# Attention with two heads side by side in the rows of TensorE and a lag of 22 steps

**Profiler page.** The page is one execution under the profiler, slowest core; times in us unless marked ns, Lnnn a source line. Parts: engine busy times, 40 slices in busy tenths (PEclk is TensorE's granted clock), DMA queues, the critical chain, the costliest instruction groups (busy, mean ns, idle before and its releaser), DMA issues. The chain is left out here.

```text
span 3267.9 us, 42926 instructions
## 1 busy us (share of the span) xinstructions
PE 2563.5 (78%) x12543; PEld 1378.2 (42%) x12543; DVE 1938.9 (59%) x4351; ACT 1305.9 (40%) x2332; POOL 48.7 (1%) x69
## 2 busy tenths in 40 slices
PE   3188459995989758999999999995368787758796
PEld 1133236663557422334334333323235554445564
DVE  6859944444122448888878877824834469972323
ACT  2134323332331440566656656672135554412212
POOL 0000000000000002000000000000000000000000
PEclk7599779997999875899999999997689998969989
DMA  2100010000000132010111011001000000000000
GB/s 82 55 0 0 0 39 14 13 13 13 1 0 1 39 117 77 11 31 21 31 31 30 22 31 38 4 2 34 0 1 1 1 1 1 1 30 0 26 0 26
DMA packets 70599, 68.16 MB, mean 21 GB/s; under 512 B 12689, under 2 KB 68241, under 8 KB 70417
## 3 DMA queue, kind: packets, MB, share of 16 engines
q1 hardware_dynamic: 70416, 65.93, 6.8%
HBM read 48.72 MB, written 16.78 MB: 20 GB/s over the span
## 5 line engine op out<-in xcount | busy, mean ns | idle before, releaser
L1332 DVE TENSOR_REDUCE att_mx<-att_MX 128x1 f32<-128x512 f32 (+3 forms) x1280 | 706.8, 605 | 140.1 <-DVEq L1330 134.2
L1315 ACT ACTIVATE att_Pr<-att_ST 128x1024 f32<-128x1024 f32 (+3 forms) x640 | 550.8, 894 | 334.3 <-ACTq L1314 331.9
L1227 PE MATMUL att_MX<-att_K,att_Q 96*128 96x512 bf16 (+3 forms) x1280 | 469.5, 370 | 53.8 <-PEq L1224 49.9
L1196 PE MATMUL att_ST<-att_Q,att_K 99*128 99x512 bf16 (+3 forms) x1280 | 435.3, 353 | 16.1 <-PEq L1268 14.5
L1210 PE MATMUL att_OV<-att_Pr,att_Vg 128*32 128x512 f32 (+3 forms) x2560 | 301.1, 542 | 0.1
L1196 PEld LDWEIGHTS att_ST<-att_Q,att_K 99*128 99x128 bf16 x1280 | 122.4, 98 | 283.7 <-issue 232.7
L1227 PEld LDWEIGHTS att_MX<-att_K,att_Q 96*128 96x128 bf16 x1280 | 126.6, 99 | 226.2 <-issue 177.9
L712 PE MATMUL cmx_pF<-cmx_xm,cmw_Wfk 128*128 128x512 f32 x256 | 129.3, 653 | 22.5 <-PEq L710 22.5
L922 PE MATMUL ffn_pF<-ffn_fT,ffn_w1T 128*128 128x512 f32 x256 | 117.7, 616 | 17.3 <-PEq L920 17.3
L721 PE MATMUL cmx_pO<-cmw_Wfv,cmx_kf 128*128 128x256 f32 x512 | 114.6, 380 | 7.2 <-PEq L719 7.2
L1230 PE MATMUL att_MX<-att_above,identb 128*128 128x128 bf16 x512 | 119.5, 234 | 0.0
(11 more groups left out here) (331 smaller groups left out, 4049.9 us busy)
## 6 DMA issues: line engine op xcount, KB each, us to landing
qk_pieces<-qkv_piece SPq DMA_DIRECT2D x48, 256.0 KB, 2.8
att_Q<-qk_pieces SPq DMA_DIRECT2D x192, 64.0 KB, 2.2
att_K<-qk_pieces SPq DMA_DIRECT2D x192, 64.0 KB, 2.2
nrm_xin<-in_x SPq DMA_DIRECT2D x8, 512.0 KB, 3.8
cmx_xin<-in_x SPq DMA_DIRECT2D x8, 512.0 KB, 3.8
out<-x SPq DMA_DIRECT2D x8, 512.0 KB, 2.9
nrm_wmod<-in_L_wmod SPq DMA_DIRECT2D x2, 1536.0 KB, 10.0
ffw_w<-in_w SPq DMA_DIRECT2D x2, 1024.0 KB, 6.9
```

Source lines behind the costliest of these rows:

```text
L1196: mm = pe.matmul(ST[:, e % 2, hh, r0:], K[0:ROWS, eg[1], n // CT, h, n % CT * P:(n % CT + 1) * P], Q[0:ROWS, eg[1], c, h, r0:], start=True ...
L1227: mm = pe.matmul(bank[:, 0:cols], Q[0:KQ, mxg[1], c, h, rr * P:(rr + 1) * P], K[0:KQ, mxg[1], w, h, 0:cols], start=True, stop=not last)
L1315: act.activation(Pr[:, e % 4, :, r0:], ST[:, e % 2, :, r0:], ACT.Exp).then_inc(p_ready, 1)
L1332: return dve.tensor_reduce(mx[:, c % 2, h * CT + rr, w:w + 1], MX[:, (u[0] - 1) % 3, 0:cols], AX.X, ALU.max)
```

**Timings so far.**

| what | value |
|---|---|
| device time, median (range) | 3275.03 us (3269.05 to 3275.74) |
| span of the profiled execution, first to last instruction | 3267.9 us |
| PE, DVE, ACT busy in the span | 2563.5, 1938.9, 1305.9 us |
| mean granted TensorE clock | 0.885 of full speed |
| reductions of the maxima, DVE L1332 | 706.8 us over 1280 |
| exponentials, ACT L1315 | 550.8 us over 640 |
| products for the maxima and for the scores, PE L1227, L1196 | 469.5 and 435.3 us, 1280 each |
| products with the values, PE L1210 | 301.1 us over 2560 |
| six DMA issues of `att_Q` from `qk_pieces` on the sync queue, at 1905.53 us | 4.26 us |

**Task.**

```python
q, k, v = proj(wq, bq), proj(wk, bk), proj(wv, bv)      # b, 16 heads, t, 16
scores = jnp.einsum('bhqd,bhkd->bhqk', q, k) * scale
mask = jnp.triu(jnp.full((t, t), NEG, jnp.float32), k=1)
attn = jax.nn.softmax(scores + mask, axis=-1)
out = jnp.einsum('bhqk,bhkd->bhqd', attn, v)
out = out.transpose(0, 2, 1, 3).reshape(b, t, d)
```

**Modification.** The lag of the scores behind the maxima is 22 steps in place of 40, across groups: the steps are run as 8 rounds of 40 and a remainder of 24. `Q` and `K` hold two heads side by side, one in partitions 0 to 63, one in 64 to 127. A maximum is computed from three products of pieces (48 rows) in place of six, two heads in the two halves. A score is the sum of two matmuls of 51 and 48 rows in one half. The masks are added with 64 rows at a time from split copies. `ST` has four banks of one head each, `Pr` two sets of four, and each exponential covers one bank. The pieces of the maxima move from VectorE to GpSimd, and the negation goes into the reduction. Loads are 24 DMAs of 32 KB for a chunk in place of 12 of 64 KB; the first keys are issued from the scalar queue. In the diff below most of the lines taken away, which the functions above show, are left out.

```diff
+    ESTEPS = [(c, n) for c in range(NC)[::-1] for n in keys[c]]
+    MSTEPS = [(c, n) for c in range(NC)[::-1] for n in tiles[c]]
+    NS = len(ESTEPS)
+    LAG = 22
+    MAIN, REST = 3 * DA, 3 * DA
+    ENDS = {c: max(j for j, s in enumerate(ESTEPS) if s[0] == c) for c in range(NC)}
+    HEADS_AT = {c: min(j for j, s in enumerate(ESTEPS) if s[0] == c) for c in range(NC)}
+    MAX_TURN = {(ENDS[c] + 2) % NS: c for c in range(NC)}
+    OUT_TURN = {(ENDS[c] + LAG + 2) % NS: c for c in range(NC)}
...
-        Q = r.sb("Q", [P, 2, NC, GH, CH], BF16)
-        K = r.sb("K", [P, 2, NC, GH, CH], BF16)
+        Q = r.sb("Q", [P, 2, 2, NC, 2, CH], BF16)
+        K = r.sb("K", [P, 2, 2, NC, 2, CH], BF16)
         Vg = r.sb("Vg", [P, 2, TT, GH, 32])
-        Pr = r.sb("Pr", [P, 4, 2, CH])
+        Pr = r.sb("Pr", [P, 2, GH, CH])
...
-        ST = r.ps("ST", [P, 2, 2, CH])
+        ST = r.ps("ST", [P, 4, CH])
...
+        PIECES = ((0, 1, 0), (0, 1, 2)), ((1, 0, 0), (2, 1, 0))
+        LOADS = 16 * 2 * 2 * 2 * 3
+        ones_in, halves_in = r.sem("ones_in"), r.sem("halves_in")
+        def load(eng, i, a, c, which=(0, 1)):
+            for m in which:
+                for part in range(2):
+                    for half in range(2):
+                        for n, x in enumerate(PIECES[m][part]):
+                            at = 64 * half + DA * n
+                            src = qk[m, x, bass.ds(i, 1), 64 * a + 32 * half:64 * a + 32 * half + 32, c * CH:(c + 1) * CH]
+                            eng.dma_start((Q, K)[m][at:at + DA, part, a, c],
+                                          src.rearrange("a (h d) t -> d (a h) t", d=DA)).then_inc(in_q[a][c], 16)
...
+        def sp_group(sp, g, old, fresh):
+            def renew(c):
+                if fresh is not None:
                     sp.wait_ge(qk_free, 1)
                     sp.sem_inc(qk_free, -1)
+                    load(sp, fresh[0], fresh[1], c)
+            renew(3)
+            if old is not None:
+                max_rows(sp, old[1], 0)
+            renew(2)
+            max_rows(sp, g[1], 3)
+            renew(1)
+            renew(0)
+            max_rows(sp, g[1], 2)
+            max_rows(sp, g[1], 1)
...
+        def now_at(j, mxg, old):
+            return (mxg, j - LAG) if j >= LAG else (old, NS + j - LAG)
...
+            def maxima(c, n, p):
+                rr, w = n % CT, c - n // CT
+                cols = (rr + 1) * P if w == c else CH
+                if p == 0 and rr == 0 and c == NC - 1:
+                    pe.wait_ge(in_q[mxg[1]][w], LOADS)
+                    pe.sem_inc(in_q[mxg[1]][w], -LOADS)
+                for half in range(2):
+                    k = slice(64 * half, 64 * half + MAIN)
+                    pe.wait_ge(mx_free, 1)
+                    pe.sem_inc(mx_free, -1)
+                    mm = pe.matmul(MX[:, (u[0] + half) % 3, 0:cols], Q[k, 0, mxg[1], c, p, rr * P:(rr + 1) * P],
+                                   K[k, 0, mxg[1], w, p, 0:cols], start=True, stop=(w < c))
+                    if w < c:
+                        mm.then_inc(mx_done, 1)
+                if w == c:
+                    for part in range(2):
+                        for half in range(2):
+                            k = slice(64 * half, 64 * half + 64)
+                            mm = pe.matmul(MX[:, (u[0] + half) % 3, rr * P:(rr + 1) * P], pick[k, part], above2[k, part],
+                                           start=False, stop=(part == 1))
+                            if part == 1:
+                                mm.then_inc(mx_done, 1)
+                u[0] += 2
+            def scores_t(eg, e, p):
+                c, n = ESTEPS[e]
+                diag = n >= CT * c
+                r0 = (n - CT * c) * P if diag else 0
+                for part in range(2):
+                    for half in range(2):
+                        if part == 0 and not (first and e == 0 and eg is mxg):
+                            pe.wait_ge(p_ready, 1)
+                            pe.sem_inc(p_ready, -1)
+                        k = slice(64 * half, 64 * half + MAIN + (3 if part == 0 else 0))
+                        mm = pe.matmul(ST[:, 2 * p + half, r0:], K[k, part, eg[1], n // CT, p, n % CT * P:(n % CT + 1) * P],
+                                       Q[k, part, eg[1], c, p, r0:], start=(part == 0), stop=(part == 1 and not diag))
+                        if part == 1 and not diag:
+                            mm.then_inc(st_done, 1)
+                if diag:
+                    for part in range(2):
+                        for half in range(2):
+                            k = slice(64 * half, 64 * half + 64)
+                            mm = pe.matmul(ST[:, 2 * p + half, r0:r0 + P], pick[k, part], below2[k, part],
+                                           start=False, stop=(part == 1))
+                            if part == 1:
+                                mm.then_inc(st_done, 1)
...
+            for j in range(NS if mxg is not None else LAG + 2):
+                eg, e = now_at(j, mxg, old) if j < LAG or mxg is not None else (None, None)
+                if mxg is not None:
+                    maxima(*MSTEPS[j], 0)
                 if eg is not None:
+                    c = ESTEPS[e][0]
+                    if first and e == 0:
+                        pe.wait_ge(ones_in, 32)
+                    if e == 0:
+                        pe.wait_ge(vg_ready, 1)
+                        pe.sem_inc(vg_ready, -1)
+                    if e == HEADS_AT[c]:
+                        pe.wait_ge(m_in[c], 32)
+                        pe.sem_inc(m_in[c], -32)
+                    for p in range(2):
+                        scores_t(eg, e, p)
+                if mxg is not None:
+                    maxima(*MSTEPS[j], 1)
+                eg, e = before_at(j, mxg, old)
+                if eg is not None:
+                    if mxg is None and e == NS - 1:
+                        pe.wait_ge(p_ready, GH)
+                        pe.sem_inc(p_ready, -GH)
+                    pv(eg, e)
...
+                for p in range(2):
+                    for half in range(2):
                         act.wait_ge(st_done, 1)
                         act.sem_inc(st_done, -1)
-                        act.activation(Pr[:, e % 4, :, r0:], ST[:, e % 2, :, r0:], ACT.Exp).then_inc(p_ready, 1)
+                        act.activation(Pr[:, e % 2, 2 * half + p, r0:], ST[:, 2 * p + half, r0:], ACT.Exp).then_inc(p_ready, 1)
+                        if e == HEADS_AT[c] and (p, half) == (1, 0) and not (first and e == 0):
+                            act_out(act, (c + 1) % NC)
...
+                            last = maxima(c, n, p, half)
+                            if not (j == ENDS[c] and p == half == 1):
+                                last.then_inc(mx_free, 1)
+                    if j == ENDS[c]:
+                        ch.link(last)
+                        dve.sem_inc(mx_free, 1)
+                        dve.tensor_reduce(mneg[:].rearrange("p s x -> p (s x)"),
+                                          mx[:, c % 2, :, :, :, 0:c + 1].rearrange("p s h r w -> p (s h r) w"),
+                                          AX.X, ALU.max, negate=True).then_inc(mneg_ready, 1)
...
+        def pool_group(pool, fresh):
+            ch = Chain(pool, mp_steps)
+            def pieces():
+                pool.wait_ge(mneg_ready, 1)
+                pool.sem_inc(mneg_ready, -1)
+                ch.link(pool.tensor_copy(mp[:, :, 0], mneg[:]))
+                ch.link(pool.tensor_tensor(mrest[:], mneg[:], mp[:, :, 0], ALU.subtract))
+                ch.link(pool.tensor_copy(mp[:, :, 1], mrest[:]))
+                pool.tensor_tensor(mp[:, :, 2], mrest[:], mp[:, :, 1], ALU.subtract).then_inc(mp_ready, 1)
...
+                load(act, 0, 0, NC - 1, (1,))
+                act.wait_ge(masks, 2)
+                act.wait_ge(S["identb_ready"], 1)
+                for full, split in ((above, above2), (below, below2), (identb, pick)):
+                    for half in range(2):
+                        for part in range(2):
+                            act.dma_start(split[64 * half:64 * half + 64, part],
+                                          full[64 * part:64 * part + 64]).then_inc(halves_in, 16)
+                for c in range(NC - 1)[::-1]:
+                    load(act, 0, 0, c, (1,))
+                act_group(act, first=True)
```

More of the change, by code:

```diff
@@ new lines, in sp_group, with before_at, turns_at @@
+            renew(3)
[9 more added lines that the diff above has]
+            return (mxg, j - LAG) if j >= LAG else (old, NS + j - LAG)
+        def before_at(j, mxg, old):
+            return (mxg, j - LAG - 1) if j > LAG else (old, NS + j - LAG - 1)
+        def turns_at(j, mxg, old):
+            t_max = t_out = None
+            if j in MAX_TURN and (old if MAX_TURN[j] == 0 else mxg) is not None:
+                t_max = MAX_TURN[j]
+            if j in OUT_TURN and (mxg if OUT_TURN[j] == NC - 1 else old) is not None:
```

(105 more changed lines are left out.)

177 lines of the change are left out of this document (68 added, 109 removed).

**Estimate beforehand.** Mixed rounds were taken at 105 us, with three engines close and TensorE largest at 102. Maxima alone 57, start 8, mixed steps 782 and remainder 48 give 895 us of attention, 100 less than before: 3175 us, from 3125 to 3235.

**Outcome.** Run time went down by 0.77%.

The changed kernel takes 3246.10 us (median of 4 runs, 3243.69 to 3250.03), against 3272.53 us for the kernel before in the same runs (3269.05 to 3275.74): a ratio of 0.9923, 95% interval 0.9909 to 0.9937. It is faster by 26 us; 3175 us were forecast, with a range from 3125 to 3235.

The account below looks back on a forecast made before the run.

Parts of the forecast that it names:

- The lag removes what overlaps nothing: Ends of attention: 18 of 40 non-overlapping steps go; maxima alone 57 us, start 8, remainder of scores 48.
- The halves run at once: TensorE products: two heads side by side with 48 rows each halve the maxima's 30 us a round; scores keep their cost.
- The forecast's other side: Halves do not overlap: scores cost twice, 148 us a round, about 3500 us; chance of slower 0.11.
- TensorE needs 102 us a round: Mixed rounds of attention: TensorE's work comes to 102 us, from 117 us a round before.
- With three engines this close I take 105 us a round.: Mixed rounds: TensorE 102 us, VectorE 91 and about 5, ScalarE about 88; 298 steps at 105 us a round, 782 us.
- VectorE needs 91 us and 5 for outputs: Mixed rounds: VectorE needs 91 us, the length of a round of maxima alone, and about 5 for outputs.
- ScalarE at 88 us a round: Mixed rounds: exponentials go from 1022 ns for two heads to two times 597, about 88 us a round.

**Why the prediction was right in its direction and wrong in its size.**

In what follows a round is the 40 steps of one group of heads, a full step is one without masks, and a bank is one of the three PSUM banks that take the products for the maxima until VectorE has reduced them. Stages are those of the profiled executions.

The main cause of what was measured: attention got shorter by 30 us, because 18 of the 40 steps of lag no longer stand at each end (34 us less with maxima alone, 35 us less with scores alone), against 31 us more in the middle, which has 18 more steps, and 7.5 us more at the start. (The kernel as a whole gained 26 us by the medians.) The steps in the middle hardly got shorter, 2.84 us in place of 2.91, because a full one is a loop over three banks and not TensorE's work: with a product for the maxima the fourth on three banks, it waits for the reduction of the step's first bank, and the products with the values, 1.00 us in one block, wait behind it. With the banks cut to two and all work the same, a full step rose from 2.67 to 3.27 us; with the reductions halved it fell to 2.41 us. For the 12 full steps of a round that have no output's turn this loop is shown. In the other 28 steps the same kind of wait is argued, not shown: halving the reductions took 7.5 us from a round of 112.4, and 4.2 of them from these 12.

Point by point:

- **The lag removes what overlaps nothing.** Right. Maxima alone were forecast at 57 us and took 58.7, the end at 48 us and took 52.3, the start 8 us more and took 7.5 us more.
- **The halves run at once.** Right. Eight products for the scores take 1.04 us; with both heads put in the same half they took 1.89 us, and a full step 3.7 us at the full clock. The forecast's other side, about 3500 us, needed this to fail.
- **TensorE needs 102 us a round.** Not contradicted. When the reductions were halved, which leaves TensorE its work, a round took 104.9 us; the need is no more than that.
- **"With three engines this close I take 105 us a round."** This is the step that failed. The rounds average 113.6 us (846.7 us for 298 steps), and 298 steps at 8.6 us a round too little are 64 us of the 71 us missed. The forecast added up what each engine needs and took the largest with a small margin. But VectorE's 96 us and TensorE's 102 us can only lie over each other if there are banks to hold what one has made and the other has not yet taken. The old order gave one product for the maxima at a time; side by side takes two banks of three at once. In the second pair of each step only one is free, the pair falls apart (0.65 us for two in place of 0.39), and the halving that the sum counted on is had for one pair of two.
- **VectorE needs 91 us and 5 for outputs.** As a sum of work this is not contradicted: leaving the outputs out took 4.0 us from each round. The kernel before pays for them as well, so they explain little of the difference: a step with this turn takes 4.2 us on average before and 4.5 us after, four times a round.
- **ScalarE at 88 us a round.** Right as a sum (86.5 us of exponentials a round), and no limit in the middle: exponentials of half the columns left a full step at 2.67 us.

The Trainium skill names both sides of this. "TensorEngine Tiling (Array Packing)", section "Performance Considerations", under "PSUM Bottleneck", has it that tiling "speeds up TensorE but not PSUM evacuation". By that rule the trace agrees: VectorE's four reductions take 2.48 us in both kernels, of a full step of 2.90 us before and 2.67 us after. The same page, in "Gotcha 1: PSUM Pressure", says that different row tiles write to different banks. The two products of a pair do so here, and with two banks in place of three the kernel took 3467.26 us.

What stays open: how the steps with masks would fit together best. A lag of 20 has masks in both lines in 4 steps of 40 in place of 6, and gave longer rounds (114.0 us against 112.4); a lag of 24, with 8 such steps, was not tried, and no run took the steps with masks apart. Four banks for the maxima were not tried, since the scores have four, the output one and the maxima three.

**What to carry to other kernels.**

When a product gets cheaper by running beside another, count the banks that it now takes at the same moment, and follow one bank round: product, wait, reduction, wait, next product. If that loop, with the longest block that stands in the same queue, is longer than each engine's sum, the loop is the step and the saving on the engine is lost. A shorter lag between two overlapped lines of work pays at both ends and can be summed from the rows; a forecast for the overlapped middle needs one step drawn in order of time, not three sums.

**What the runs showed of the hardware.**

- A product over 48 rows and 512 columns takes as long as one over 99 rows (0.39 us each), and a change between the two heights costs 0.10 us each time: 0.32 us from product to product in place of 0.22. The kernel before, only given 48 rows for its maxima, took 3554.93 us in place of 3270.87; some 167 us of this are longer rounds at the full clock, and most of the rest is a lower clock. The Trainium skill, in "TensorEngine Tiling (Array Packing)", "Tiling Modes", says that changing the tiling mode drains TensorE. The wait of 0.10 us at each change fits that; no run shows the drain itself.
- With products in one half of the rows at a time, TensorE was busy all of 274 us and was granted 0.50 of the full clock (1.2 GHz) for all of them; in the changed kernel, with the two halves side by side, it was busy 569.49 of 600 us at 0.98. Being busy did not keep the clock there. That was one execution, but it does not stand alone: the kernel before with 48 rows for its maxima had TensorE busy 115.60 of 116 us at 0.52, and the kernel before, with maxima alone, 23.88 of 25 us at 0.50. What lowered the clock is open.
- Half a block of the products with the values (256 of 512 columns, eight products) holds the next product back by 0.57 us and the whole one by 1.00 us, so cutting the block in two costs about 0.14 us.
